# Moving twelve of sixteen gather-and-add tiles from a stage of their own into layer 3's projection loop

### What is the reference?

```python
y = yb[eid, jnp.minimum(pos, CAP - 1)] * (w * valid)[:, None]
out = jnp.zeros((N, Dx), x.dtype).at[tok].add(y)
...
def _layernorm(x, axis=-1, eps=1e-05):
    m = jnp.mean(x, axis=axis, keepdims=True)
    v = jnp.var(x, axis=axis, keepdims=True)
    return (x - m) / jnp.sqrt(v + eps)
...
def proj(W, b):
    y = x @ W.T + b
    return y.reshape(B, S, nh, d).transpose(0, 2, 1, 3)
```

### What does the change do?

Tiles 0 to 3 (block 0) are still gathered ahead of layer 3's loop, now inside its block of code, so that the loads of layer 3's weights start beside them. Tiles 4 to 15 are gathered and added one block ahead inside the loop: VectorE weighs a tile after every second of the eight `mixed` steps and adds the four at the `k`/`v` steps; TensorE transposes them ahead of `gate`, `k0`, `k1` and `k2`. The next block's mean moves from `f0` to `f1`, its variance from `V0` to `V1`. The four blocks of the loop are written out. The methods of `Gather` hold the statements of the old stage.

```diff
@@ -270,11 +270,8 @@
 
 def each_pair(eng, body):
 
-    with eng.Fori(0, NB // 2 - 1) as it:
-        for p in range(2):
-            body(2 * it + p, p, True)
-    for p in range(2):
-        body(NB - 2 + p, p, p == 0)
+    for b in range(NB):
+        body(b, b % 2, b < NB - 1)
 
 def project(pe, out, weights, moving, chunks=C):
@@ -1390,7 +1387,7 @@
     k.v_chain.base += NB * per_block
 
-def layer2(core):
+def layers2and3(core):
 
@@ -1403,14 +1400,16 @@
         def sb(name, shape, dt=F32):
             return ctx.enter_context(nc.sbuf_tensor(name, shape, dt))
 
-        rows = sb("rows", [P, TT, D])
         slot_in, slot_out = sb("slot_in", [P, TOPK, TT], I32), sb("slot_out", [P, TOPK, TT], I32)
         share = sb("share", [P, TOPK, TT])
         sent = Tally(nc, ctx, "sent")
         with ExitStack() as inner:
-            layer2_blocks(core, inner, Route(core, inner, slot_in, slot_out, share), rows, sent)
+            rows = inner.enter_context(nc.sbuf_tensor("rows", [P, TT, D], F32))
+            with ExitStack() as innermost:
+                layer2_blocks(core, innermost, Route(core, innermost, slot_in, slot_out, share), rows, sent)
         with ExitStack() as inner:
-            experts(core, inner, slot_out, share, sent)
+            experts(core, inner, sent)
+        layer3(core, slot_out, share)
 
 class Route:
...
@@ -1813,56 +1812,63 @@
             walk(dve, expert)
 
-    res, acc = sb("res", [P, 2, TOPK, D]), sb("acc2", [P, 2, D])
...
+class Gather:
 
+    def __init__(self, core, ctx, slot_out, share):
+        nc = core.nc
+        self.core, self.slot_out, self.share = core, slot_out, share
+        self.res = ctx.enter_context(nc.sbuf_tensor("res", [P, 2, TOPK, D], F32))
+        self.acc = ctx.enter_context(nc.sbuf_tensor("acc2", [P, 2, D], F32))
+        self.fetched = [Tally(nc, ctx, f"fetched{n}") for n in range(2)]
+        self.summed, self.turned, self.added = Tally(nc, ctx, "summed"), Tally(nc, ctx, "acc_turned"), Tally(nc, ctx, "added")
+
+    def fetch(self, pool, t):
+        if t >= 2:
+            pool.wait_ge(self.summed.sem, 4 * (t - 1))
+        for c in range(TOPK):
+            pool.indirect_dma_start(
+                out=self.res[:, t % 2, c, :], out_offset=None, in_=self.core.io["slots_y"],
+                in_offset=bass.IndirectOffsetOnAxis(ap=self.slot_out[:, c, t:t + 1], axis=0),
+                bounds_check=SLOTS - 1, oob_is_err=False).then_inc(self.fetched[t % 2].sem, 16)
+
+    def weigh(self, dve, t):
+        dve.wait_ge(self.fetched[t % 2].sem, 16 * TOPK * (t // 2 + 1))
+        if t >= 2:
+            dve.wait_ge(self.turned.sem, t - 1)
+        a = self.acc[:, t % 2, :]
+        dve.tensor_scalar(a, self.res[:, t % 2, 0, :], self.share[:, 0, t:t + 1], None, ALU.mult)\
+           .then_inc(self.summed.sem, 1)
+        for c in range(1, TOPK):
+            dve.wait_ge(self.summed.sem, 4 * t + c)
+            dve.scalar_tensor_tensor(a, self.res[:, t % 2, c, :], self.share[:, c, t:t + 1], a, ALU.mult, ALU.add)\
+               .then_inc(self.summed.sem, 1)
+
+    def turn(self, pe, t):
+
+        k = self.core
+        pe.wait_ge(self.summed.sem, 4 * (t + 1))
+        if t >= 2:
+            pe.wait_ge(self.added.sem, t - 1)
+        for c in range(C):
+            m = pe.transpose(k.ps[:, t % 2, c * P:(c + 1) * P], self.acc[:, t % 2, c * P:(c + 1) * P], k.ident[:, :])
+        m.then_inc(self.turned.sem, 1)
+
+    def add(self, dve, t):
+        k = self.core
+        dve.wait_ge(self.turned.sem, t + 1)
+        xs = k.x[:, :, t * P:(t + 1) * P]
+        dve.tensor_tensor(xs, xs, k.ps[:, t % 2, :].rearrange("p (c n) -> p c n", c=C), ALU.add)\
+           .then_inc(self.added.sem, 1)
+
+    def wait_added(self, eng, b):
+
+        eng.wait_ge(self.added.sem, TPB * (b + 1))
 
+def layer3(core, slot_out, share):
     nc, k, io = core.nc, core, core.io
     with ExitStack() as ctx:
         def sb(name, shape, dt=F32):
...
@@ -1921,6 +1927,7 @@
     grp = Groups(core, "".join("a" if n[0] in "pf" or n == "kT" else "v" for n in order), ring=6)
     chain = Chain(k.v_chain)
     per_block = 31
+    TURNS = ["gate", "k0", "k1", "k2"]
 
     with nc.Block() as block:
         def choose(dve, b):
@@ -1972,9 +1979,11 @@
                 grp.wait_block(pe, b)
                 norm.wait_ready(pe, b)
                 for g, name in enumerate(order):
-                    if more and name == "f0":
+                    if more and name in TURNS:
+                        gather.turn(pe, TPB * (b + 1) + TURNS.index(name))
+                    if more and name == "f1":
                         norm.tensor_mean(pe, b + 1)
-                    if more and name == "V0":
+                    if more and name == "V1":
                         norm.tensor_var(pe, b + 1, 1 - p)
                     if name == "k0":
                         pe.wait_ge(k.loaded.sem, k.loaded.base)
@@ -2005,6 +2014,8 @@
                         m = project(pe, out, lambda c: xn[:, c, tile], lambda c: wv[:, c, :])
                     m.then_inc(k.filled.sem, 1)
 
+            for i in range(TPB):
+                gather.turn(pe, i)
             norm.tensor_mean(pe, 0)
             norm.tensor_var(pe, 0)
             pe.wait_ge(k.loaded_first.sem, k.loaded_first.base)
@@ -2047,7 +2058,7 @@
                     act.activation(fq[:, n % 2, :], k.ps[:, grp.bank(g), :], ACT.Copy).then_inc(k.emptied_a.sem, 1)
                     grp.wait_emptied(act, b, g)
                     split.high(act, b, 8 + n, fq[:, n % 2, :])
-                    if more and n == 0:
+                    if more and n == 1:
                         norm.scalar_square(act, b + 1, 1 - p)
                 split.wait_free(act, b, 12)
                 grp.wait_filled(act, b, at["kT"])
@@ -2086,7 +2097,11 @@
                     split.low(dve, b, n, mixed[:, n % 2, :])
                     if n == 5:
                         choose(dve, b)
+                    if more and n % 2 == 1:
+                        gather.weigh(dve, TPB * (b + 1) + n // 2)
                 for t in range(TPB):
+                    if more:
+                        gather.add(dve, TPB * (b + 1) + t)
                     for u, name in enumerate("kv"):
                         g = at[f"{name}{t}"]
                         grp.wait_filled(dve, b, g)
@@ -2099,10 +2114,10 @@
                         chain.link(dve.tensor_reduce(dst.rearrange("p a d -> p (a d)"),
                                                      prod[:, :].rearrange("p (h d) -> p d h", d=DH), X_AXIS, ALU.add))
                 dve.memset(gsum[:, 0:1], 0.0).then_inc(k_ready.sem, 1)
-                if more:
-                    norm.vector_centre(dve, b + 1)
                 for n in range(C):
                     split.low(dve, b, 8 + n, fq[:, n % 2, :])
+                    if more and n == 0:
+                        norm.vector_centre(dve, b + 1)
                 split.low(dve, b, 12, kT[:, :], DH)
                 if more:
                     norm.vector_scale(dve, b + 1, 1 - p)
@@ -2114,20 +2129,31 @@
                                       k.ps[:, grp.bank(g), :], bv[:, :], ALU.add).then_inc(k.emptied_v.sem, 1)
                 assert chain.n == per_block, chain.n
 
+            gather.weigh(dve, 0)
+            for i in range(TPB):
+                if i + 1 < TPB:
+                    gather.weigh(dve, i + 1)
+                gather.add(dve, i)
             norm.vector(dve, 0)
             each_pair(dve, body)
 
         @block.gpsimd
         def _(pool):
+            for i in range(TPB):
+                gather.fetch(pool, i)
             for b in range(NB):
+                gather.wait_added(pool, b)
                 norm.pool_x(pool, b)
                 norm.pool_squares(pool, b, b % 2)
+                if b + 1 < NB:
+                    for i in range(TPB):
+                        gather.fetch(pool, TPB * (b + 1) + i)
     grp.close()
     split.close()
     k.v_chain.base += 2 + NB * per_block
 
-def program(nc, io, upto=4, start=0):
+def program(nc, io, upto=3, start=0):
     def scratch(name, shape, dt=BF16):
         io[name] = nc.dram_tensor(name, shape, dt, kind="Internal").ap()
 
...
```

More of the change, by code:

```diff
@@ L1707, in layer2_blocks, with experts @@
     route.close()
-def experts(core, ctx, slot_out, share, sent):
+def experts(core, ctx, sent):
     nc, k, io = core.nc, core, core.io
@@ L1865, in layer3 @@
-def layer3(core):
+class Gather:
[41 more added lines that the diff above has]
+        eng.wait_ge(self.added.sem, TPB * (b + 1))
@@ L1873, in layer3 @@
         with ExitStack() as inner:
-            layer3_blocks(core, inner, v_all, v_one)
+            layer3_blocks(core, inner, v_all, v_one, Gather(core, inner, slot_out, share))
         w_out, b_out = sb("w_out3", [P, C, D]), sb("b_out3", [P, C])
@@ L1882, in layer3, with layer3_blocks @@
         project_out(core, o_kept, w_out, b_out, io["out"])
-def layer3_blocks(core, ctx, v_all, v_one):
+def layer3_blocks(core, ctx, v_all, v_one, gather):
```

(4 more changed lines are left out.)

### What did one profiled run look like?

One profiled execution on the slowest core, in us unless ns is written; L12 is line 12 of the kernel. 1 busy time (PEld: TensorE's weight loads), 2 busy tenths in 40 slices (PEclk: granted clock), 3 DMA queues, 4 the chain that ended last, 5 costly groups with the idle time before them and its releaser, 6 DMA issues. The chain is left out here.

```text
span 4515.1 us, 51534 instructions
## 1 busy us (share of the span) xinstructions
PE 3968.8 (88%) x19697; PEld 1674.3 (37%) x19880; DVE 2068.5 (46%) x3969; ACT 1324.2 (29%) x1885; POOL 278.4 (6%) x322
## 2 busy tenths in 40 slices
PE   6658999899997997899988639996889999999998
PEld 2223444344443221444457414442223333333333
DVE  7785000121222872322212245654666666676661
ACT  6775000011110352111112102221334444444442
POOL 0000000000000011211100240000000000000000
PEclk8888999899998896899999859996999999999999
DMA  3114100200001100200059752213210210001001
GB/s 108 29 29 156 50 9 0 86 14 14 14 14 24 34 18 33 85 20 15 12 189 353 256 168 77 75 65 82 50 43 20 53 30 23 23 16 30 21 4 38
DMA packets 131191, 268.59 MB, mean 59 GB/s; under 512 B 19540, under 2 KB 62420, under 8 KB 128560
## 3 DMA queue, kind: packets, MB, share of 16 engines
q1 hardware_dynamic: 107312, 216.70, 15.0%
q0 software_dynamic: 12288, 28.21, 2.1%
q10 hardware_dynamic: 11392, 20.98, 1.2%
HBM read 182.11 MB, written 89.06 MB: 60 GB/s over the span
## 5 line engine op out<-in xcount | busy, mean ns | idle before, releaser
L1023 DVE TENSOR_REDUCE part_max<-ps 128x1 f32<-128x512 f32 (+2 forms) x1600 | 897.4, 603 | 481.7 <-PE ps L916 412.9
L1004 ACT ACTIVATE expT<-ps 128x1024 f32<-128x1024 f32 (+3 forms) x800 | 672.9, 893 | 970.6 <-PE ps L951 821.8
L916 PE MATMUL ps<-kst,qst 128*128 128x512 bf16 (+7 forms) x1417 | 431.5, 360 | 44.0 <-DVE part_max L1023 38.3
L945 PE MATMUL ps<-qf,kf 32*128 32x512 f32 (+6 forms) x3200 | 424.4, 601 | 32.0 <-ACT expT L1004 11.6
L283 PE MATMUL ps<-xn,wa 128*128 128x512 f32 x768 | 345.0, 610 | 67.7 <-issue 58.4
L283 PE MATMUL ps<-xn,wf 128*128 128x512 f32 x832 | 359.9, 594 | 10.7 <-DVE wf L1363 10.7
L283 PE MATMUL ps<-xn_in,wf 128*128 128x512 f32 (+1 forms) x704 | 304.9, 595 | 24.0 <-DMA xn_in<-xn_saved 21.3
L965 PE MATMUL ps<-expT,ones 128*32 128x512 f32 (+3 forms) x2560 | 293.3, 530 | 0.0
L434 ACT ACTIVATE cand<-bit,table,step 128x264 f32<-128x264 int32 x512 | 259.2, 594 | 59.0 <-DVE bit L469 59.0
L916 PEld LDWEIGHTS ps<-kst,qst 128*128 128x128 bf16 (+1 forms) x1600 | 134.5, 99 | 303.8 <-DVE part_max L1023 233.8
L283 PEld LDWEIGHTS ps<-xn,wa 128*128 128x128 f32 x768 | 149.4, 196 | 262.8 <-issue 255.0
(11 more groups left out here) (248 smaller groups left out, 4259.6 us busy)
## 6 DMA issues: line engine op xcount, KB each, us to landing
w_exp<-in_L_we SPq DMA_DIRECT2D x64, 768.0 KB, 5.5
slots_x<-zero SPq DMA_DIRECT2D x4, 4096.0 KB, 28.4
xe<-slots_x SPq DMA_DIRECT2D x64, 256.0 KB, 7.4
slots_y<-ye ACTq DMA_DIRECT2D x64, 256.0 KB, 6.5
qst<-q_p SPq DMA_DIRECT2D x128, 128.0 KB, 3.1
q_p<-halves SPq DMA_DIRECT2D x36, 256.0 KB, 2.7
idx<-in_L_idx SPq DMA_DIRECT2D x68, 132.0 KB, 2.1
wf<-in_L_wq SPq DMA_DIRECT2D x3, 2816.0 KB, 17.0
```

Of the source, the lines that this page charges most:

```text
L916: pe.matmul(k.ps[:, bank, 0:width], qst[0:K_M, b % 2, g, i * P:(i + 1) * P], kst[0:K_M, keys, 0 if quads[u].shared else g, c * TB:c * TB + ...
L945: m = pe.matmul(k.ps[:, g, cols], kf[at:at + K_S, keys, j * P:(j + 1) * P], qf[at:at + K_S, slot, cols], start=not diagonal, stop=not whol ...
L1004: act.activation(expT[:, s % 2, heads, span(s)], k.ps[:, heads, span(s)], ACT.Exp, scale=scale).then_inc(exp_done.sem, 1)
L1023: dve.tensor_reduce(part_max[:, b % 2, TPB * g + i, c:c + 1], k.ps[:, bank, 0:width], X_AXIS, ALU.max).then_inc(max_emptied.sem, 1)
```

### How fast was the old version?

| what | before |
|---|---|
| time, median of 3 runs | 4521.35 us (4518.22 to 4521.99) |
| the profiled execution: its time / its span | 4516.89 us / 4515.1 us |
| TensorE busy over the span | 3968.8 us (88%) |
| VectorE busy over the span | 2068.5 us (46%) |
| 2560 to 2668 us (gather stage and the barrier): TensorE busy, VectorE busy, granted clock | 19.92, 56.85, 0.51 |
| 2800 to 2850 us (first half of block 1 of layer 3): the same | 50.00, 35.16, 1.00 |
| 2850 to 2900 us (its second half): the same | 49.22, 21.38, 1.00 |

### What was expected?

GpSimd's issues and the gathered data bound the gather stage, TensorE layer 3's loop. 68 us off the path less 7 (transposes), 32 (waits for VectorE) and 5 (shared DMA) gave 24 us saved: 4497 us, range 4480 to 4514 us.

### Faster or slower?

The edit hardly moved the run time (-0.45%).

The changed kernel takes 4500.67 us (median of 6 runs, 4494.23 to 4508.22) against 4521.62 us for the kernel before (6 runs, 4518.22 to 4527.36): a ratio of 0.9955, 95% interval 0.9942 to 0.9967. It is 21 us faster, 0.45%.

The account below looks back on a forecast made before the run.

Parts of the forecast that it names:

- Twelve tiles leave the path: Gather stage ahead of layer 3's loop: moving twelve tiles away takes 68 us off the path.
- The gathers share the DMA engines with the weight loads: Start of layer 3: the first four gathers share the DMA engines with its weight loads, costing about 5 us, an estimate.
- Twelve sets of transposes: Layer 3's loop, on TensorE: about 0.6 us a set at full clock, 7 us together.
- TensorE stands ahead of `k1`: Layer 3's loop: TensorE waits about 10.7 us for VectorE's add of tile 0, in three blocks 32 us.
- The later norm still fits: Layer 3's loop: the next block's norm, moved later, still fits ahead of the block's end; no cost given.
- way to a slower kernel: Layer 3's loop: late norm and lower clock cost some 25 us in three blocks, near 4530 us; slower overall 7%.

### Why was the prediction right?

Its time, 4497 us, is 4 us under the measured 4500.67 us, and the mechanism of its main cost held; one cost was forecast at half its size and one was missing from the sum. The main cause of the outcome: 68 us of gathering, weighing, transposing and adding left the serial path between the experts and layer 3, and about 50 us came back, so that the kernel takes 4500.67 us instead of 4521.62 us. Most of that, 28.5 us, is TensorE standing three times for an add of VectorE; with the third and fourth of a block's four sets of transposes placed three and two groups later in TensorE's order, and nothing else changed, the kernel took 4471.91 us instead of 4500.67 us.

- *Twelve tiles leave the path, 68 us.* Right. With the weight loads held back behind the gathers, the stretch from the first gather to the first projection was 52.5 us instead of 120.8 us, 68.3 us less.
- *The gathers share the DMA engines with the weight loads, 5 us.* The mechanism was right; the size, which no row had behind it, was too small: 9.35 us (61.8 us from the first gather to the first projection, against 52.5 us with the loads held back). It lies all in the first tile, whose data came 17.3 us after the first issue instead of 7.7 us; the tiles behind it kept their spacing of 5.7 us. 6 MB of weights had been asked for between 0.8 us ahead of the first gather and 2.4 us behind it, and from 2557 to 2577 us the DMA engines moved 380 to 459 GB/s. The Trainium skill, "DMA: Bandwidth & Descriptors", section "SWDGE vs HWDGE vs iDMA", says that transfers issued from GpSimd and from the other engines go into different queues of the same 16 DMA engines, which take them in turn. The run with the loads held back agrees that they share the engines, by the 9.35 us; that the engines take them in turn, no run here shows.
- *Twelve sets of transposes, 7 us.* Right in kind, a little too large. The row of a set at full clock shows 0.60 us, as forecast, but the sets overlap with what follows, and a set costs 0.44 us: 5.3 us in all.
- *TensorE stands ahead of `k1` (the third of a block's `k`/`v` groups) for VectorE's add, 10.7 us in each of three blocks, 32 us.* Right in place, cause and size: 10.78, 10.34 and 7.38 us. In block 1 TensorE arrived 45.9 us after the block's first projection and the add ended at 56.1 us; 46.5 and 57.2 us were forecast. In the third stand TensorE came 3.4 us later because its clock had fallen ahead of it, and had about that much less to wait, so that its block, 110.4 us, was no longer than block 1 with 111.2 us.
- *The later norm still fits.* Right: the mean did not wait in the loop of the changed kernel, and ahead of each block TensorE waited 0.8 us for VectorE's last V group, as before.
- *The step that was missing from the sum.* The prediction named a falling clock only as part of the way to a slower kernel. The blocks grew by 10.7, 15.1, 14.4 and 0.0 us, 40.2 us together; less 28.5 us of standing and 5.3 us of transposes, 6.4 us are left. They are the net of matmuls at a lower clock: by the rows, some 10.6 us in the changed kernel's blocks 0 to 2, less 4.7 us that block 0 of the kernel before lost in the same way. Of the 10.6 us, 5.9 lie right behind the three stands, where the transposes took 0.9 us instead of 0.44 and `k1` and `v1` 7.98, 9.44 and 8.28 us instead of 7.03; 1.4 us lie at the start of block 0, and 3.4 us ahead of the third stand. The way to a slower kernel that the prediction named, some 25 us lost in each of three blocks through a late norm and a lower clock, did not come: the norm was in time, and the blocks grew by 10.7 to 15.1 us.

The sum as measured: 68.3 - 9.4 - 28.5 - 5.3 - 6.4 = 18.7 us from the first gather to the end of layer 3's blocks, against 24 us forecast. The stands and transposes came out 5 us cheaper than forecast, the weight loads beside the gathers and the clock 11 us dearer; that the total is this close is in part luck. The medians differ by 21 us, and the 2 us between the two are within what runs of one kernel differ by.

The granted clock of the changed kernel in a stretch that holds the second stand and in the one behind it (columns: stretch, its length, busy time of TensorE, its weight loads, VectorE, ScalarE and GpSimd, then granted clock, share of the DMA engines, GB/s):

```profile
2764.00:2774.00 10.00, 10.00 (x34) 4.94 (x33) 8.35 (x31) 2.17 (x3) 2.88 (x3) 1.00 0.69 206
2774.00:2785.00 11.00, 0.66 (x4) 0.56 (x4) 9.40 (x16) 1.26 (x2) 0.00 (x0) 0.62 0.28 96
2785.00:2795.00 10.00, 10.00 (x23) 4.60 (x22) 5.22 (x7) 0.00 (x0) 0.00 (x0) 0.74 0.00 0
2795.00:2839.00 44.00, 43.59 (x107) 19.19 (x104) 24.07 (x25) 9.89 (x13) 17.78 (x12) 1.00 0.31 99
```

Busy for 0.66 of 11 us, TensorE is granted 0.62 on average, part of it at its lower level of 1.2 GHz; the next 10 us, fully busy, still have 0.74, and then it is back at 2.4 GHz. The Trainium skill, "TensorE: Matmul & The Clock Gate", section "What's actually happening", puts this down to a gate that lets fewer clock pulses through or all of them, by how busy the engine has been a little before. These rows agree. The rows at the end of this document do not fit it: there the clock fell with TensorE busy, by its records, in every us.

VectorE's average load would have said that there is room: in the kernel before it was busy 35 of 50 us in the first half of a block and 21 in the second. The order says otherwise. In the first half it goes through its steps one behind the other and comes late to the k products, and the new transposes ahead of `k1` made TensorE depend on a point behind all of them. With the same four transposes ahead of `gate`, `k0`, `v2` and `k3`, TensorE waited 0.26 us there in block 1, and blocks 1 and 2 took 100.0 and 99.8 us instead of 111.2 and 110.4 us.

### What carries over to other kernels?

When work is moved from a serial stage into a loop that another engine bounds, the free share of the helping engine is not enough to judge it: write down at which moment that engine reaches the step that the bounding engine will wait for, and place the consumer behind it. Here moving two sets of transposes by three and two places in TensorE's order was worth 29 us, more than the whole change had won. Where two streams of transfers begin together, the small one that the path needs first should go first: 9.35 us of the path here. And an effect of a few us in a kernel whose spans differ by 10 us ahead of the changed place is read from the stretch, not from the total.

### What did the runs show of the hardware?

The granted clock also fell where TensorE had not stood at all. In block 2 of the changed kernel (columns as above):

```profile
2871.00:2874.00 3.00, 3.00 (x21) 2.24 (x20) 2.65 (x4) 0.32 (x1) 0.67 (x1) 1.00 0.83 286
2874.00:2877.00 3.00, 3.00 (x21) 2.96 (x21) 2.27 (x5) 0.63 (x1) 2.39 (x3) 0.75 0.49 118
2877.00:2881.00 4.00, 4.00 (x9) 1.86 (x8) 2.68 (x8) 2.17 (x3) 1.12 (x2) 0.50 0.93 274
```

It fell to its lower level during the `gate` group, 32 matmuls of 16 columns in 4.12 us (3.64 us at full clock) behind a set of transposes, with TensorE busy in every us of it. The four matmuls of the two rotations behind it, which take 1.96 us in block 1, took 3.76 us here:

```profile
2876.49 3.76 PE L1999 MATMUL ps<-plain,rot 128*128 128x512 f32 x4
```

The same happened behind `gate` in block 3 of the three further kernels that keep the moved tiles (two transposes placed later, the last weighing behind the add, weights held back), where there are no transposes: that block took 95.2 to 95.3 us instead of 93.5. In block 0 the rotations behind `gate` took 2.71 to 3.66 us in five of the six kernels, all but the changed one. It did not happen in blocks 1 to 3 of the kernel before (96.1, 96.0 and 93.6 us). In all these cases the clock fell while or just after TensorE went through `gate`'s 32 small matmuls, and in the other blocks it stayed up through the same matmuls; what decides is open, and no run here was made to tell.
